# The launch of an adaLN block: fills moved to GpSimd, work on chunk 0 put first, loads on two queues, and split parts written once

### What does this kernel compute?

```python
mod = (silu(c) @ wmod).reshape(4, 6, 1, 128)
sa, ca, ga, sb, cb, gb = (mod[:, n] for n in range(6))
ga, gb = (sign(g) * maximum(abs(g), 0.25) for g in (ga, gb))   # sign(0) is +1
h = layernorm(x) * (1 + ca) + sa
q, k, v = split_heads(h @ Wq.T), split_heads(h @ Wk.T + bk), split_heads(h @ Wv.T)
attn = softmax(einsum('bhqd,bhkd->bhqk', q, k) * 8**-0.5)
x = x + ga * (merge_heads(attn @ v) @ Wo.T + bo)
h = layernorm(x) * (1 + cb) + sb
lin = lambda a, w: fp4(a) @ fp4(w).T          # blocks of 16, scale = max/6
x = x + gb * lin(silu(lin(h, w_gate)) * lin(h, w_up), w_down)
```

### Which lines change?

Five things are changed, all but the fourth in the launch alone:

- The fills of `qop` (VectorE) and `kop` (ScalarE, in two halves) become two fills on GpSimd; the second stands behind the inverse roots of the two layer norms. `s_fill` counts to 3.
- c and the four attention weights are loaded from ScalarE's queue, x and wmod first on SyncE's.
- VectorE normalises chunk 0 after its statistics and half of chunk 1's; TensorE and ScalarE take `k` of chunk 0 ahead of the turn of chunk 1.
- The parts are written to DRAM less often: k as upper, lower, upper (3 instead of 4), q as upper, lower (2 instead of 4). Each read of 32 partitions becomes two of 16, which take overlapping (k) or equal (q) parts. This holds for the writes and reads of the main loop too.
- TensorE does 12 turns of the identity matrix, whose result nobody reads, before it waits for the weights.

```diff
-    kparts_d = nc.dram_tensor("kparts", [4, P, T], F32, kind="Internal").ap()
-    qparts_d = nc.dram_tensor("qparts", [4, P, T], F32, kind="Internal").ap()
+    kparts_d = nc.dram_tensor("kparts", [3, P, T], F32, kind="Internal").ap()
+    qparts_d = nc.dram_tensor("qparts", [2, P, T], F32, kind="Internal").ap()
...
         def _(sp):
-            sp.dma_start(c_sb[:, :], c_d).then_inc(s_c, 16)
             sp.dma_start(xin[:, 0], xt_d[:, 0:QT, :]).then_inc(s_xin[0], 16)
             sp.dma_start(wmod[:, :], wmod_d).then_inc(s_wmod, 16)
-            for n, w in enumerate((wq_d, wk_d, wv_d, wo_d)):
-                sp.dma_start(wraw4[:, n, :], w).then_inc(s_w4, 16)
...
-                for n in range(2):
-                    view = dram.rearrange("(n s) p t -> n s p t", n=2)[n] if which else dram.rearrange("(s n) p t -> n s p t", n=2)[n]
-                    sp.dma_start(view[:, :, cols].rearrange("s p t -> p s t"), src).then_inc(written, 16)
+                sp.dma_start(dram[0:2, :, cols].rearrange("s p t -> p s t"), src).then_inc(written, 16)
+                if which:
+                    sp.dma_start(dram[2, :, cols], src[:, 0]).then_inc(written, 16)
             def load_k(g, b):
                 for a in range(2):
-                    rows = kparts_d.rearrange("s (d h) t -> (s d) h t", h=NH)[:, NR * g + a:NR * g + NR:2, b * S:(b + 1) * S]
-                    sp.dma_start(kop[HALF * a:HALF * a + ROWS, 2 * g:2 * g + 2], rows).then_inc(s_kq[g], 16)
+                    for n in range(2):
+                        rows = kparts_d[n:n + 2].rearrange("s (d h) t -> (s d) h t", h=NH)[:, NR * g + a:NR * g + NR:2, b * S:(b + 1) * S]
+                        at = HALF * a + 2 * HD * n
+                        sp.dma_start(kop[at:at + 2 * HD, 2 * g:2 * g + 2], rows).then_inc(s_kq[g], 16)
...
+            for _ in range(12):
+                turn(mx_ps[1][:, 0:P], ident[:, :])
             pe.wait_ge(s_w4, 64)
...
             p_turn(0)
+            p_proj("k", 0, 1)
             p_turn(1)
-            p_proj("k", 0, 1)
...
         def _(act):
-            act.wait_ge(s_id, 3)
-            put(kop[:, 0:4, :].bitcast(F32R), one_col[:, :].unsqueeze(2).to_broadcast([P, 4, S])).then_inc(s_fill, 1)
+            act.dma_start(c_sb[:, :], c_d).then_inc(s_c, 16)
+            for n, w in enumerate((wq_d, wk_d, wv_d, wo_d)):
+                act.dma_start(wraw4[:, n, :], w).then_inc(s_w4, 16)
             act.wait_ge(s_cT, 1)
             nc.scalar.activation(cth[:, :], mx_ps[0][:, 0:B], ACT.Tanh, scale=0.5).then_inc(s_cth, 1)
-            put(kop[:, 4:8, :].bitcast(F32R), one_col[:, :].unsqueeze(2).to_broadcast([P, 4, S])).then_inc(s_fill, 1)
...
         def _(pool):
+            nc.gpsimd.memset(qop[:, :, :], 0.0).then_inc(s_fill, 1)
             for cc in range(2):
                 pool.wait_ge(s_pve, cc + 1)
                 tt(prs[:, cc, :], pve[:, cc, :], negpow[:, :], ALU.pow).then_inc(s_prs, 1)
+            nc.gpsimd.memset(kop[:, :, :], 1.0).then_inc(s_fill, 1)
             nc.gpsimd.memset(ffraw[:, :], 0.0).then_inc(s_ffz, 1)
...
         def _(dve):
-            v.memset(qop[:, :, :], 0.0).then_inc(s_fill, 1)
...
-            for cc in range(2):
-                for t in range(QT):
-                    p_stats(cc, t)
-                p_eps(cc)
-            dve.wait_ge(s_colp, 1)
-            v.tensor_copy(sa_tab[:, :], mx_ps[0][:, 512:512 + B]).then_inc(s_col, 1)
-            v.tensor_scalar(ca_tab[:, :], mx_ps[0][:, 528:528 + B], 1.0, None, ALU.add).then_inc(s_col, 1)
-            for cc in range(2):
+            def p_first(cc):
                 dve.wait_ge(s_prs, cc + 1)
                 for t in range(QT):
                     v.tensor_scalar(own(cc, pxn0, pxn1)[:, t, :], xin[:, cc, t, :], pmv[:, cc, t, 0:1], prs[:, cc, t:t + 1], ALU.subtract, ALU.mult)\
                         .then_inc(s_pxd, 1)
+            for t in range(QT):
+                p_stats(0, t)
+            p_eps(0)
+            p_stats(1, 0)
+            p_stats(1, 1)
+            p_first(0)
+            dve.wait_ge(s_colp, 1)
+            v.tensor_copy(sa_tab[:, :], mx_ps[0][:, 512:512 + B]).then_inc(s_col, 1)
+            v.tensor_scalar(ca_tab[:, :], mx_ps[0][:, 528:528 + B], 1.0, None, ALU.add).then_inc(s_col, 1)
+            p_stats(1, 2)
+            p_stats(1, 3)
+            p_eps(1)
+            p_first(1)
```

More of the change, by code:

```diff
@@ L73, in adaln_block @@
         negpow = sb("negpow", [P, QT])
-        one_col = sb("one_col", [P, 1])
         wT = sb("wT", [P, 4, P])
@@ L180, in adaln_block @@
             sem(n) for n in ("c_in", "wmod_in", "w4_in", "bk_in", "bo_in", "ff_in"))
-        s_id0, s_id, s_fill, s_ffz = sem("ident_zero"), sem("ident_ready"), sem("fills"), sem("ff_zeroed")
+        s_id0, s_id, s_fill, s_ffz, s_ones = sem("ident_zero"), sem("ident_ready"), sem("fills"), sem("ff_zeroed"), sem("v_ones")
         s_cT, s_cth, s_csl, s_cbc, s_colp, s_col = (
@@ L252, in adaln_block @@
         RN, MN = {}, {}
-        for key in (("w",), ("pT", 0), ("pT", 1), ("k", 0), ("q", 0), ("k", 1), ("v", 0), ("v", 1), ("q", 1),
+        for key in (("w",), ("pT", 0), ("k", 0), ("pT", 1), ("q", 0), ("k", 1), ("v", 0), ("v", 1), ("q", 1),
                     ("row", 0), ("row", 1), ("row", 2), ("row", 3)):
@@ L312, in write_parts @@
                 src = own(cc, parts0, parts1)[:, which]
-                for n in range(2):
-                    view = dram.rearrange("(n s) p t -> n s p t", n=2)[n] if which else dram.rearrange("(s n) p t -> n s p t", n=2)[n]
-                    sp.dma_start(view[:, :, cols].rearrange("s p t -> p s t"), src).then_inc(written, 16)
+                sp.dma_start(dram[0:2, :, cols].rearrange("s p t -> p s t"), src).then_inc(written, 16)
+                if which:
+                    sp.dma_start(dram[2, :, cols], src[:, 0]).then_inc(written, 16)
             def load_k(g, b):
                 for a in range(2):
-                    rows = kparts_d.rearrange("s (d h) t -> (s d) h t", h=NH)[:, NR * g + a:NR * g + NR:2, b * S:(b + 1) * S]
-                    sp.dma_start(kop[HALF * a:HALF * a + ROWS, 2 * g:2 * g + 2], rows).then_inc(s_kq[g], 16)
+                    for n in range(2):
+                        rows = kparts_d[n:n + 2].rearrange("s (d h) t -> (s d) h t", h=NH)[:, NR * g + a:NR * g + NR:2, b * S:(b + 1) * S]
+                        at = HALF * a + 2 * HD * n
+                        sp.dma_start(kop[at:at + 2 * HD, 2 * g:2 * g + 2], rows).then_inc(s_kq[g], 16)
             def load_q(g, c):
                 for a in range(2):
-                    rows = qparts_d.rearrange("s (d h) t -> (s d) h t", h=NH)[:, NR * g + a:NR * g + NR:2, c * CH:(c + 1) * CH]
-                    sp.dma_start(qop[HALF * a:HALF * a + ROWS, 2 * g:2 * g + 2], rows).then_inc(s_kq[g], 16)
+                    for n in range(2):
+                        rows = qparts_d.rearrange("s (d h) t -> (s d) h t", h=NH)[:, NR * g + a:NR * g + NR:2, c * CH:(c + 1) * CH]
+                        at = HALF * a + 2 * HD * n
+                        sp.dma_start(qop[at:at + 2 * HD, 2 * g:2 * g + 2], rows).then_inc(s_kq[g], 16)
             def write_shift(j):
@@ L340, in _ @@
             write_parts(1, 1, kparts_d, (s_lod, 3), s_kw)
-            sp.wait_ge(s_fill, 5)
-            sp.wait_ge(s_qw, 32)
+            sp.wait_ge(s_fill, 3)
+            sp.wait_ge(s_qw, 16)
             load_q(0, 0)
@@ L377, in _ @@
                         load_k(j % NG, j // NG // 2)
-                    sp.wait_ge(s_qw, 32 * (j // NG + 1))
+                    sp.wait_ge(s_qw, 16 * (j // NG + 1))
                     load_q(j % NG, j // NG)
@@ L462, in mx @@
                     if u % 16 == 0:
-                        pe.wait_ge(s_kq[g], 32 * (j // NG + 1) + 32 * (j // NG // 2 + 1))
+                        pe.wait_ge(s_kq[g], 64 * (j // NG + 1) + 64 * (j // NG // 2 + 1))
                     mxfree(("mx", u))
@@ L490, in _ @@
             pe.wait_ge(s_col, 2)
-            pe.wait_ge(s_fill, 5)
+            pe.wait_ge(s_fill, 3)
             for u in range(2 * LEAD):
@@ L794, in v_out @@
                 if cc == 0:
-                    act.wait_ge(s_fill, 5)
+                    act.wait_ge(s_ones, 1)
                 need(act, s_pv, 32 * (cc - 2) - 32 * (cc % 2) if cc >= 4 else 0)
@@ L880, in _ @@
             p_mod(0)
+            p_out("k", 0)
             p_mod(1)
-            p_out("k", 0)
             p_out("q", 0)
@@ L891, in _ @@
             act.wait_ge(s_kw, 64)
-            act.wait_ge(s_qw, 64)
+            act.wait_ge(s_qw, 32)
             def x_out(h):
@@ L974, in _ @@
             nc.gpsimd.memset(negpow[:, :], -0.5).then_inc(s_id, 1)
-            nc.gpsimd.memset(one_col[:, :], 1.0).then_inc(s_id, 1)
-            pool.wait_ge(s_id, 3)
+            pool.wait_ge(s_id, 2)
+            nc.gpsimd.memset(qop[:, :, :], 0.0).then_inc(s_fill, 1)
             for cc in range(2):
@@ L1177, in _ @@
             v = nc.vector
-            v.memset(qop[:, :, :], 0.0).then_inc(s_fill, 1)
```

(13 more changed lines are left out.)

### Where does the old version spend its time?

How to read it: one execution, slowest core, us unless ns; L and a number is a source line. 1 busy time by engine, 2 the same in 40 slices (tenths; PEclk the granted TensorE clock), 3 DMA queues, 4 the chain that set the end, 5 groups by cost and what they waited for, 6 DMA issues and landing times.

```text
span 902.3 us, 14117 instructions
## 1 busy us (share of the span) xinstructions
PE 831.8 (92%) x5050; PEld 336.9 (37%) x5050; DVE 755.2 (84%) x1017; ACT 658.4 (73%) x1304; POOL 361.5 (40%) x370
## 2 busy tenths in 40 slices
PE   5599899999999999999999999999999999999975
PEld 3243333333333433344333433344333433334444
DVE  6497997888898789987898789887898889895776
ACT  6016677878878788877878788777877787787841
POOL 2001153153583627634583627534581528433000
PEclk9559999999999999999999999999999999999976
DMA  3910300041113001041113001041110000000000
GB/s 112 272 34 2 118 24 13 25 130 48 36 48 106 25 2 37 13 129 48 48 49 106 13 1 37 14 129 36 48 48 13 13 19 19 13 2 1 25 1 23
DMA packets 33228, 42.53 MB, mean 47 GB/s; under 512 B 3908, under 2 KB 18696, under 8 KB 33160
## 3 DMA queue, kind: packets, MB, share of 16 engines
q1 hardware_dynamic: 33160, 41.65, 15.8%
HBM read 22.24 MB, written 18.87 MB: 46 GB/s over the span
## 4 chain that ended last, share of the span: by engine, by line
PE 72%; DVE 17%; ACT 6%; issue 3%; DMA 1%; SPq 0%; POOL 0%; DVEq 0%; POOLq 0%; ACTq 0%
PE ring L504 27%; PE o_ps L411 24%; DVE nm L1235 10%; PE ring L411 9%; PE ring L408 5%; ACT prob L911 5%; PE mx L467 4%; ACT osb L752 1%; PE mx L411 1%; DMA kparts<-prob 1%; PE ring L528 1%; DVE hsc L1335 1%; DMA kop<-kparts 0%; DVE hmax L1330 0%; DVE qop L1178 0%
## 5 line engine op out<-in xcount | busy, mean ns | idle before, releaser
L1235 DVE TENSOR_REDUCE nm<-mx 128x1 f32<-128x1024 f32 x512 | 613.3, 1215 | 113.3 <-PE mx L467 107.7
L911 ACT ACTIVATE prob<-ring 128x512 f32<-128x512 f32 x992 | 529.3, 602 | 115.8 <-PE ring L504 111.5
L467 PE MATMUL mx<-kop,qop 62*128 62x512 f32 x1024 | 397.0, 466 | 17.7 <-DMA kop<-kparts 8.7
L504 PE MATMUL ring<-qop,kop 64*128 64x512 f32 x992 | 373.3, 452 | 15.1 <-ACT prob L911 12.7
L411 PE MATMUL o_ps<-prob,vst 128*9 128x512 f32 (+1 forms) x2112 | 270.1, 583 | 12.5 <-ACT osb L752 11.2
L504 PEld LDWEIGHTS ring<-qop,kop 64*128 64x128 f32 x992 | 162.7, 185 | 278.2 <-ACT prob L911 233.6
L467 PEld LDWEIGHTS mx<-kop,qop 62*128 62x128 f32 x1024 | 170.6, 191 | 52.3 <-DVE nm L1235 36.2
L411 PEld LDWEIGHTS o_ps<-prob,vst 128*9 128x9 f32 x2112 | 32.2, 88 | 88.9 <-ACT prob L911 49.2
L1072 POOL TENSOR_TENSOR attn<-nsb,rden 128x128 f32<-128x128 f32 x31 | 12.7, 409 | 128.2 <-DVE rden L1250 128.2
L1085 POOL TENSOR_SCALAR tg<-gc 128x352 f32<-128x352 f32 x24 | 33.3, 1388 | 20.2 <-DVE gc L1343 20.2
L752 ACT ACTIVATE shift<-ring 32x128 f32<-32x128 f32 x32 | 8.6, 267 | 41.5 <-PE ring L408 41.1
(11 more groups left out here) (178 smaller groups left out, 789.5 us busy)
## 6 DMA issues: line engine op xcount, KB each, us to landing
qop<-qparts SPq DMA_DIRECT2D x64, 128.0 KB, 3.8
kop<-kparts SPq DMA_DIRECT2D x32, 256.0 KB, 3.9
kparts<-parts SPq DMA_DIRECT2D x14, 512.0 KB, 3.6
qparts<-parts SPq DMA_DIRECT2D x14, 512.0 KB, 4.7
xin<-in_L_attn_x SPq DMA_DIRECT2D x8, 256.0 KB, 3.3
qop<-shift SPq DMA_DIRECT2D x128, 4.0 KB
xres<-in_L_attn_x SPq DMA_DIRECT2D x8, 256.0 KB, 2.8
out<-res SPq DMA_DIRECT2D x7, 256.0 KB, 2.6
```

The source lines that it names most:

```text
L467: last = nc.tensor.matmul(mxbank(("mx", u))[:, half * 512:(half + 1) * 512], qop[rows, 2 * g + v, q * P:(q + 1) * P].bitcast(F32R), kop[ro ...
L504: nc.tensor.matmul(free(("st", i, kt, idx))[:, :], kop[at:at + SROWS, 2 * g + r // 2, kt * P:(kt + 1) * P].bitcast(F32R), qop[at:at + SROW ...
L911: nc.scalar.activation(prob[:, kt % 2, head(i, kt, idx), :], ps[:, :], ACT.Exp, scale=SCALE).then_inc(s_emp, 1)
L1235: v.tensor_reduce(nm[:, j % 2, col:col + 1], mxbank(("mx", u))[:, :], AX_X, ALU.max, negate=True).then_inc(s_mxe, 1)
```

### How fast was the old version?

| what | before |
|---|---|
| time, median of 3 runs | 903.81 us |
| time of the profiled execution | 904.05 us |
| its span | 902.3 us |
| PE (TensorE) busy | 92% of the span |
| VectorE (DVE) busy | 84% |
| ScalarE (ACT) busy | 73% |
| GpSimd (POOL) busy | 40% |
| DMA queue, share of 16 engines | 15.8% |
| chain that ended last | PE 72%, DVE 17%, ACT 6% |

### What did the forecast say?

The prediction took a serial chain in the launch, up to the first `mx` product at 32.6 us, to set the time there. Terms 2.5 - 1 + 3.5 - 1 = 4 us, perhaps 5, gave 899.4 us, between 897.2 and 901.8.

### Did it help?

New time over old: 1.0038, so close to no change.

The changed kernel takes 907.43 us (median of 6, 906.33 to 907.70) against 903.85 us before; the ratio is 1.0038, 95% interval 1.0025 to 1.0051. It is slower by about 3.6 us, where I had forecast 4.4 us faster. The profiled execution took 906.33 us with a span of 904.5 us; it was the fastest of the six, so its trace shows 2.2 us of the loss in its span (902.3 before).

A forecast was written before the change was run, and what follows sets the result against it.

The forecast's parts named there:

- the price of the collision: Launch: the GpSimd fill of `kop` slows some 4 us of VectorE work, costing about 1 us.
- the 8 us which I had worked out for the fill of `kop`: Launch, GpSimd: filling 8192 columns takes an estimated 8 us, from about 11 to 19 us.
- The rival: Launch: long GpSimd fill ends after 25 us, holds reads; doubled issues delay operands; 1 us lost, 905 us; slower: 0.03.
- 2.5 us up to the split of chunk 1's k: Launch: the 3.47 us fill of `qop` leaves VectorE; about 2.5 us of that should show.
- the sentence on the order: Launch, VectorE: chunk 0 first helps chunk 1's k split little, as that split still stands behind its normalising; no size given.
- 3.5 us for the writes: Launch: 2 MB instead of 3 MB written before the first read, with shorter issue, gains 3.5 us.
- 1 us against for the reads: Launch: same bytes in twice as many read issues, about 1 us more before `kop` is whole.
- its clock was at 0.50: TensorE still idles before `mx`, so its granted clock falls to 0.50 as before and `mx` keeps its rate.
- The main loop behind step 0: Main loop: queue and DMA have slack, so fewer writes bring nothing there.
- one for one: Everything behind the first `mx` product is bound by TensorE or VectorE and moves along by the launch's full gain.

### Why was the prediction wrong?

**The main cause.** The kernel became slower because the fill of `kop`, put on GpSimd as one instruction of 8192 columns, ran just as VectorE normalised chunk 1. VectorE's instructions here have one tensor as input and work in SBUF, and the first of them stood still until GpSimd's run of fills was over: 8.47 us for the four, which took 1.57 us before. With that fill put on ScalarE and all the rest of the change kept, they took 1.60 us, the first `mx` product started 6.51 us earlier, and the kernel took 901.1 us, against 907.43 us with it on GpSimd and 903.75 to 903.85 us before. The cause is worth 6.3 us; the rest of the change gains 2.7 us. With the same fill on GpSimd and the normalising written with two SBUF inputs, it took 1.14 us and the wait moved to the next one-input instruction, a copy held for 7.03 us.

By the Trainium skill, SBUF — State Buffer, section Who interferes with whom, this is the exclusive pair of ports that VectorE and GpSimd share: a one-input `tensor_scalar` or copy in the two-port mode needs it, two SBUF inputs collide only with a GpSimd instruction that reads, and the loser blocks for the other's whole instruction. The traces agree, with 7.89 us for one instruction, and 1.14 us for four in the other form; they add that the block lasted over fills that follow each other at once. That these instructions ran in the two-port mode stands in no trace.

**The step that failed.** I took the price of the collision as "the same slowing on some 4 us of VectorE work costs about 1 us". I had read it off as a factor: 1.57 us instead of 1.10 while a GpSimd fill of 1.09 us ran. The old trace has these four instructions so (shortest, median and longest in ns, then first and last start in us):

```profile
L1220 DVE TENSOR_SCALAR prob<-xin,pmv,prs x4: 327/564/986, 11.7 to 12.9; 128x128 f32<-128x128 f32 x4
```

The first began 0.19 us behind that fill (11.71 against 11.52) and was the longest, 0.99 us; it ended at 12.70, 0.09 us behind the fill. That is a wait for the rest of the fill, and in these traces the wait grew with the length of the fills (0.99 us beside 1.09 us of them, 7.89 us beside 7.9), and not with the length of VectorE's work. Read as a wait, the 8 us which I had worked out for the fill of `kop` would have put 7 to 8 us on the chain, beyond all the gains. The term measured 6.9 us instead of 1, off by about 6 us, and it alone turned the sign.

**The rival was wrong too.** I named a fill that ends too late and holds back the reads, for 905 us. The fill ended at 18.25 us and held no read: it held the arithmetic from which those reads come.

**The fill of `qop` off VectorE, and the order.** I counted 2.5 us up to the split of chunk 1's k, all of it from the fill, and said that putting chunk 0 first helps little. The statistics of chunk 0 began 1.81 us earlier, behind the tanh (first row of them, before and then after):

```profile
6.89 0.21 DVE pst L1192
```

```profile
5.08 0.21 DVE pst L1193
```

The first normalising even started 2.51 us earlier (8.02 against 10.53). Yet the first `mx` product waits for chunk 1's k, and the second normalising started only 0.30 us earlier (11.41 against 11.71). The new order puts chunk 0's normalising ahead of chunk 1's last statistics, while it used to run during the wait for GpSimd's second inverse root; from the first statistics to that root it is now 5.29 us instead of 3.67. So the order costs 1.6 us here. It gives as much back behind the normalising, where chunk 0 is out of the way: chunk 1's k is split 5.20 us later in the kernel with the fill on ScalarE, instead of 6.88 before, a gain of 1.68 us (0.87 in the changed kernel). Up to the split that kernel gains 1.9 us (18.23 against 20.16): about what the earlier statistics bring, 1.8, and hardly anything from the order, which no run tried alone. So by this working the sentence on the order held, and the term was 0.6 us too high.

**The writes and reads.** I counted 3.5 us for the writes and 1 us against for the reads. In the changed kernel they were 4.03 and 1.41; with this part alone 3.17 and 1.56. The direction and the rough size held. The loss on the reads is probably not from the issues alone: the reads move 150 GB/s where they moved 255, with the DMA engines busy throughout.

**The rest.** TensorE idled ahead of `mx` and its clock was at 0.50 through that stage, as forecast. The main loop behind step 0 hardly gained or lost: the distance between the two kernels stayed at 2.2 to 2.4 us. But not everything behind the first `mx` product moved along one for one, as I had written: of 3.11 us, 0.76 came back inside step 0. The loads on two queues and the twelve turns were not tried by themselves; the turns ran from 2.5 to 5.3 us.

### What carries over to other kernels?

Before fills or other long work go to GpSimd, look at what VectorE does in SBUF in that stretch: each copy or one-input `tensor_scalar` on the chain may have to wait for the whole of GpSimd's run, and cutting the run into back-to-back pieces did not help reliably (8 of 10 executions took as long as with one piece). Put such a fill where VectorE is idle or works with two inputs in SBUF (tried here beside a fill alone), or give it to ScalarE. When two engines slow each other in a trace, compare the end of the slow instruction with the end of the other engine's: if they match, price the collision as a wait of the other's length and not as a factor. And when a product needs two inputs, only what speeds up the later one counts.

### What was not expected of the hardware?

**One fill or sixteen.** In the traced execution, 16 fills of 512 columns and one of 1120, back to back for 8.5 us, held one VectorE instruction for 8.49 us. The same program also ran in 900.66 and 900.96 us, so who gets in between may be a matter of small offsets. Why is open.

**Two reads into 16 partitions are slower than one into 32.** Windows of the stretch in which `kop` and `qop` are read, before and then after; in both the DMA engines are fully busy:

```profile
36.00:48.00 12.00, 11.08 (x20) 4.68 (x20) 11.12 (x11) 0.00 (x0) 0.00 (x0) 0.50 1.02 265
```

```profile
36.00:48.00 12.00, 10.17 (x20) 4.21 (x19) 10.35 (x9) 0.00 (x0) 0.00 (x0) 0.50 1.05 152
```

A read used to fill 32 partitions, now two reads fill 16 each with the same rows, at 152 instead of 265 GB/s. The Trainium skill, SBUF — State Buffer, section Door 1: The DMA port swizzle, says that a transfer's speed hangs on how many of the 16 SBUF ports its partitions reach; by its table 32 partitions reach 8 and 16 reach 4. The direction agrees; with the parts alone changed, the stretch from 34 to 44 us also fell, from 255 to 148 GB/s. But no run here varied the partitions by themselves.

**The clock returns at another distance.** Windows around the first scores, before (which start at 63.10 us) and then after (66.21 us):

```profile
68.00:70.00 2.00, 2.00 (x10) 0.83 (x6) 1.12 (x3) 0.46 (x1) 0.00 (x0) 0.50 0.00 0
70.00:72.00 2.00, 2.00 (x14) 0.64 (x14) 1.96 (x4) 1.61 (x4) 0.00 (x0) 0.85 0.00 0
```

```profile
68.00:70.00 2.00, 2.00 (x7) 1.04 (x7) 1.97 (x4) 1.75 (x5) 0.00 (x0) 0.50 0.00 0
70.00:72.00 2.00, 2.00 (x13) 0.58 (x14) 1.97 (x5) 0.49 (x2) 0.00 (x0) 0.73 0.00 0
```

TensorE is busy throughout in both, and in both its clock goes from 0.50 to 1.00 between 70 and 72 us, although the scores began 3.1 us later after the change. So the kernel after runs less of its main loop at the low clock, and that goes with the 0.76 us that came back in step 0. The other traces of this case fit. In the table the rise is an estimate from the mean granted clock of the stretch of 2 us in which it falls, taken as a step from 0.50 to 1.00; rise and reciprocal of step 0 are counted from the start of the scores:

| kernel | scores start, us | stretch of the rise | mean clock in it | rise, us | reciprocal, us |
|---|---|---|---|---|---|
| fill in 16 pieces | 66.85 | 70 to 72 | 0.58 | 4.8 | 39.31 |
| after | 66.21 | 70 to 72 | 0.73 | 4.9 | 39.34 |
| fill on ScalarE | 59.70 | 64 to 66 | 0.66 | 5.7 | 39.67 |
| parts alone | 61.85 | 68 to 70 | 0.88 | 6.6 | 40.07 |
| before | 63.10 | 70 to 72 | 0.85 | 7.5 | 40.10 |
| normalising with two inputs | 64.21 | 70 to 72 | 0.52 | 7.7 | 40.16 |

The later the clock rises, the longer step 0 takes, over all six traces. The difference is up to 0.85 us. What sets the moment of the rise was not found, and it was not varied by itself. The other five executions of the changed kernel were 0.8 to 1.4 us longer than the profiled one; whether the clock returned later in them is not known.
